# Last 24 side halves in a rebuilt self attention 2, two streams of loads on another queue, and shared rounding in the last pair

**Profile.** How to read it: one execution, slowest core, us unless ns; L and a number is a source line. 1 busy time by engine, 2 the same in 40 slices (tenths; PEclk the granted TensorE clock), 3 DMA queues, 4 the chain that set the end, 5 groups by cost and what they waited for, 6 DMA issues and landing times. The chain is left out here.

```text
span 1866.1 us, 42246 instructions
## 1 busy us (share of the span) xinstructions
PE 1747.8 (94%) x16477; PEld 900.9 (48%) x16477; DVE 1320.2 (71%) x2305; ACT 1131.5 (61%) x1689; POOL 969.3 (52%) x1021
## 2 busy tenths in 40 slices
PE   7989999989999999999999999999999888888898
PEld 3476788866666222222222222222333466666554
DVE  1362877787667999999999999999600364677622
ACT  2180566646633878878778887878877355565311
POOL 1010455539940888888788888888888110000000
PEclk9999999989999999999999999999999999899999
DMA  6002544457775011101110111100010262343000
GB/s 233 0 2 35 128 121 123 115 139 199 199 195 178 17 31 26 27 16 24 26 26 16 25 26 27 23 17 2 18 40 30 66 182 73 107 172 140 2 0 10
DMA packets 93732, 132.42 MB, mean 71 GB/s; under 512 B 9415, under 2 KB 83243, under 8 KB 93180
## 3 DMA queue, kind: packets, MB, share of 16 engines
q1 hardware_dynamic: 92684, 128.39, 25.4%
q10 hardware_dynamic: 864, 1.51, 0.3%
HBM read 89.78 MB, written 38.55 MB: 69 GB/s over the span
## 5 line engine op out<-in xcount | busy, mean ns | idle before, releaser
L1212 DVE TENSOR_REDUCE c_top<-c_ps 128x1 f32<-128x500 f32 x1344 | 815.5, 672 | 44.2 <-PE c_ps L938 37.9
L856 POOL TENSOR_SCALAR c_values<-c_values 125x896 f16<-125x896 f32 x768 | 721.5, 939 | 193.7 <-ACT c_values L1425 148.3
L1425 ACT ACTIVATE c_values<-c_ps 125x896 f32<-125x896 f32 x768 | 665.8, 917 | 173.4 <-PE c_ps L1028 158.9
L1040 PE MATMUL c_ps<-c_values,c_total 125*32 125x448 f32 x3072 | 369.9, 552 | 1.9 <-ACT c_values L1416 1.9
L938 PE MATMUL c_ps<-kx,c_qx 64*128 64x500 f16 x1152 | 285.2, 379 | 13.9 <-DVE c_top L1212 10.1
L1028 PE MATMUL c_ps<-c_qx,kx 64*125 64x448 f16 x1536 | 252.2, 366 | 0.0
L877 PE MATMUL c_ps<-shared_w,c_rows 128*125 128x256 f32 x768 | 183.1, 381 | 0.0
L1028 PEld LDWEIGHTS c_ps<-c_qx,kx 64*125 64x125 f16 x1536 | 105.3, 136 | 122.8 <-ACT c_values L1425 83.4
L877 PEld LDWEIGHTS c_ps<-shared_w,c_rows 128*125 128x125 f32 x768 | 144.9, 189 | 24.1 <-issue 0.2
L954 PE MATMUL c_ps<-kx,x_T 64*128 64x500 f16 x384 | 145.5, 379 | 3.3 <-DVE c_top L1212 3.2
L938 PEld LDWEIGHTS c_ps<-kx,c_qx 64*128 64x128 f16 x1152 | 71.8, 96 | 152.1 <-DVE c_top L1212 136.7
(11 more groups left out here) (282 smaller groups left out, 2167.2 us busy)
## 6 DMA issues: line engine op xcount, KB each, us to landing
c_rows<-in_ctx_T SPq DMA_DIRECT2D x96, 250.0 KB, 4.4
kx<-k_parts SPq DMA_DIRECT2D x192, 93.8 KB, 3.7
v<-c_halves SPq DMA_DIRECT2D x96, 132.8 KB
c_v<-v SPq DMA_DIRECT2D x16, 796.9 KB
k_parts<-c_parts SPq DMA_DIRECT2D x48, 250.0 KB, 2.6
k_T<-c_kback SPq DMA_DIRECT2D x48, 250.0 KB, 7.0
c_kT<-k_T SPq DMA_DIRECT2D x16, 750.0 KB
f_wgu<-in_f_Wgu SPq DMA_DIRECT2D x2, 1408.0 KB, 16.8
```

The lines of the kernel that those rows point to most:

```text
L856: nc.gpsimd.tensor_scalar(probs[:, n % SLOTS], expo[:, n % SLOTS], ROUND_AT, 1.0, ALU.add, ALU.mult).then_inc(s["rounded"], 1)
L1040: last = nc.tensor.matmul(ps[32 * g:32 * g + 32, 3, 0:TOKENS], total[:], expo[:, n % SLOTS, g % 2, :], start=(at == 0), stop=False, skip_g ...
L1212: nc.vector.tensor_reduce(top[:, pair % 2, tile, at:at + 1], ring(n)[:, 0:BLOCK], AX.X, ALU.max)\
L1425: nc.scalar.activation(expo[:, n % SLOTS], ps[0:KP, 4 + 2 * (n % 2):6 + 2 * (n % 2), 0:TOKENS], ACT.Exp, scale=UNSCALE, bias=LN255).then_i ...
```

**Starting point.**

| what | value |
|---|---|
| time, median of 3 runs | 1875.49 us (1870.27 to 1878.4) |
| the profiled execution's own time | 1867.82 us |
| its span | 1866.1 us |
| TensorE busy | 1747.8 us (94%) |
| VectorE busy | 1320.2 us (71%) |
| ScalarE busy | 1131.5 us (61%) |
| GpSimd busy | 969.3 us (52%) |
| granted TensorE clock, mean | 0.985 of full speed |

**Reference program.**

```python
x = _layernorm(x + _L0_attn_ref(x, ...))
x = _layernorm(x + _L0_xattn_ref(x, ctx_2048, ...))   # quantised cross attention over 12000 keys, 16 heads
x = _layernorm(x + _L0_ffn_ref(x, ...))
x = _layernorm(x + _L1_attn_ref(x, ...))              # self attention 2: 16 heads of 16, causal, ALiBi
x = _layernorm(x + _L1_xattn_ref(x, ctx_2048, mask, ...))
x = _layernorm(x + _L1_ffn_ref(x, ...))

# in _L0_xattn_ref: the attention is rounded to steps of its maximum before the value product
attn = softmax(einsum('bhqd,bhkd->bhqk', q, k))
attn = _fq_unsigned(attn, axis=-1)
out = einsum('bhqk,bhkd->bhqd', attn, v)

# in _L1_xattn_ref: keys and values of all 12000 rows; these projections are the "side" work
k = proj(at, Wk, bk, T)
v = proj(at, Wv, bv, T)
```

**Modification.** Phase c0 loses its last 24 side halves, and in the last pair every second tile is rounded by VectorE instead of GpSimd. Phase a1 gets those 24 halves: two before its loop of groups, the others spread over the loop's 20 steps, with their own loads of rows and stores of results on SyncE's queue. The loads of the next stages (four halves of keys and values, the experts' weights) are issued from ScalarE's queue instead. The loop itself is rebuilt: one exponential for a group without accumulated sums, GpSimd adds the negated maximum, the values carry a column of ones so that the sums come out of the value product, the division is done once for each row tile, the transposes come three groups behind and the value products four, and the filler matmuls of the loop are gone.

```diff
-LATE_SIDE_PLACE = "pair", 0
+LATE_PARTS = 4 * SIDE_LATE
...
+SHARED_FROM = (PAIRS - 1) * KT
+
+
+def pool_rounded(n):
+
+    return min(n, SHARED_FROM) + max(0, n - SHARED_FROM + 1) // 2
...
-        elif (what, i) == LATE_SIDE_PLACE and sides:
-            yield "side", sides.pop(0)
...
                 for n in range(PAIRS * KT):
+                    if n >= SHARED_FROM and n % 2 == 1:
+                        continue
                     pool.wait_ge(s["exp"], n + 1)
...
-                    else:
-                        n = place["side", part]
-                        bank, done = ring(n), s["given"]
-                        ring_free(n)
...
-                    pe.wait_ge(s["rounded"], 2 * b + 2)
+                    pe.wait_ge(s["rounded"], pool_rounded(2 * b + 2))
+                    if 2 * b >= SHARED_FROM:
+                        pe.wait_ge(s["rounded_late"], (2 * b - SHARED_FROM) // 2 + 1)
...
+                def round_late(n):
+                    dve.wait_ge(s["exp"], n + 1)
+                    if n >= SLOTS:
+                        dve.wait_ge(s["pv"], (n - SLOTS) // 2 + 1)
+                    nc.vector.tensor_scalar(probs[:, n % SLOTS], expo[:, n % SLOTS], ROUND_AT, 1.0,
+                                            ALU.add, ALU.mult).then_inc(s["rounded_late"], 1)
...
-                        act.wait_ge(s["rounded"], n - SLOTS + 1)
+                        act.wait_ge(s["rounded"], pool_rounded(n - SLOTS + 1))
+                        if n - SLOTS > SHARED_FROM:
+                            act.wait_ge(s["rounded_late"], (n - SLOTS + 1 - SHARED_FROM) // 2)
...
+        raw = sb("a1_raw", [TP, TT, H, HD + 1])
+        inv = sb("a1_inv", [TP, TT, H])
+        lowest = sb("a1_lowest", [TP, 3, 4])
+        shift, expo = sb("a1_shift", [TP, 3, 4, TP]), sb("a1_expo", [TP, 3, 4, TP])
+        turned = sb("a1_turned", [TP, 2, 4, TP])
...
+        def sides_after(g):
+
+            return min(LATE_PARTS, SIDES_FIRST + (g + 1) * LATE_PARTS // SIDE_STEPS)
+
+        def sides_at(g):
+
+            return range(sides_after(g - 1) if g > 0 else SIDES_FIRST, sides_after(g))
...
-                for n in range(4):
-                    load_half(sp, k, n)
-                for i in range(EXPERT_LOADS):
-                    load_expert(sp, k, d, k.experts_loaded, i)
+                def load_unit(m):
+                    if m >= 2:
+                        sp.wait_ge(s["side_given"], 4 * (m - 2) + 4)
+                    at = (SIDE_EARLY + m) * UNIT
+                    sp.dma_start(side_rows[:, m % 2], ctx_src[:, :, at:at + UNIT]).then_inc(side_loaded[m % 2], 16)
+
+                for m in range(2):
+                    load_unit(m)
+                for part in range(LATE_PARTS):
+                    m, kind, half = part // 4, part // 2 % 2, part % 2
+                    unit = SIDE_EARLY + m
+                    if (kind, half) == (0, 0):
+                        continue
+                    sp.wait_ge(s["side_taken"], part + 1)
+                    if kind == 0:
+                        at = unit % HALF_UNITS * UNIT
+                        sp.dma_start(k.k1_T[unit // HALF_UNITS][:, :, at:at + UNIT], side_k[:, m % 2])\
+                            .then_inc(k_stored[m % 2], 16)
+                    else:
+                        if half == 1 and m + 2 < SIDE_LATE:
+                            load_unit(m + 2)
+                        sp.dma_start(k.v1[unit // HALF_UNITS][:, unit % HALF_UNITS * 2 + half, :],
+                                     side_v[:, half].rearrange("p h e -> p (h e)"))\
+                            .then_inc(v_stored[half], 16)
+                for a in range(2):
+                    sp.wait_ge(k_stored[a], SIDE_LATE // 2 * 16)
+                for a in range(2):
+                    sp.wait_ge(v_stored[a], SIDE_LATE * 16)

             @block.gpsimd
             def _(pool):
...
+                for g in range(GROUPS):
+                    pool.wait_ge(s["shifted"], g + 1)
+                    nc.gpsimd.tensor_tensor(shift[:, g % 3], shift[:, g % 3],
+                                            bcast(lowest[:, g % 3, :].unsqueeze(2), [TP, 4, TP]), ALU.add)\
+                        .then_inc(s["lowered"], 1)
...
-                keep_busy(nc, k, ps[:, 7, :], 22)
+                keep_busy(nc, k, ps[:, 7, :], 12)
+
+                def side(part):
+                    m, kind, half = part // 4, part // 2 % 2, part % 2
+                    if part % 4 == 0:
+                        pe.wait_ge(side_loaded[m % 2], (m // 2 + 1) * 16)
+                    if part >= 2:
+                        pe.wait_ge(s["side_taken"], part - 1)
+                    for c in range(C2):
+                        if kind == 0:
+                            last = nc.tensor.matmul(side_bank(part)[:, 0:UNIT],
+                                                    side_w[:, 0, c, half * 128:(half + 1) * 128],
+                                                    side_rows[:, m % 2, c, :], start=(c == 0), stop=(c == C2 - 1),
+                                                    skip_group_check=True)
+                        else:
+                            last = nc.tensor.matmul(side_bank(part)[0:KP, :],
+                                                    side_rows[:, m % 2, c, half * KP:(half + 1) * KP],
+                                                    side_w[:, 1, c, :], start=(c == 0), stop=(c == C2 - 1),
+                                                    skip_group_check=True)
+                    last.then_inc(s["side_given"], 1)
+
+                for part in range(SIDES_FIRST):
+                    side(part)
...
+                for g in range(GROUPS + PRODUCT_AT):
+                    if g < GROUPS:
+                        p = g // 4
+                        if g >= 2:
+                            pe.wait_ge(s["added"], g - 1)
+                        for j in range(4):
+                            h = 4 * (g % 4) + j
+                            last = nc.tensor.matmul(sc[g % 2][:, j * TP:(j + 1) * TP],
+                                                    q_heads[:, h // 8, h % 8, p * TP:(p + 1) * TP],
+                                                    k_T[:, h // 8, p * TP:(p + 1) * TP], start=True, stop=True)
+                        last.then_inc(s["scored"], 1)
+                    i = g - TURN_LAG
+                    if 0 <= i < GROUPS:
+                        pe.wait_ge(s["exp"], i + 1)
+                        if i >= 2:
+                            pe.wait_ge(s["turned_sb"], i - 1)
+                        for j in range(4):
+                            last = nc.tensor.transpose(pt[i % 2][:, j * TP:(j + 1) * TP], expo[:, i % 3, j, :],
+                                                       k.ident[0:TP, 0:TP])
+                        last.then_inc(s["turned"], 1)
+                    i = g - PRODUCT_AT
+                    if i == 0:
+                        pe.wait_ge(s["v_ones"], 1)
+                        pe.wait_ge(s["v_sb"], 1)
+                    if i >= 0:
+                        pe.wait_ge(s["turned_sb"], i + 1)
+                        if i >= 2:
+                            pe.wait_ge(s["raw"], i - 1)
+                        for j in range(4):
+                            last = nc.tensor.matmul(o[i % 2][:, j * (HD + 1):(j + 1) * (HD + 1)],
+                                                    turned[:, i % 2, j, :], v[:, i // 4, 4 * (i % 4) + j, :],
+                                                    start=True, stop=True)
+                        last.then_inc(s["product"], 1)
+                    for part in sides_at(g):
+                        side(part)
+                keep_busy(nc, k, ps[:, 2, :], 6)
+                pe.wait_ge(s["o_rows"], TT)
                 transpose_rows(nc, k, ps[:, 0:2, 0:TOKENS], o_rows).then_inc(s["oT"], 1)
                 keep_busy(nc, k, ps[:, 5, :], 4)
                 pe.wait_ge(s["oT_sb"], 1)
+                pe.wait_ge(s["side_taken"], LATE_PARTS)
                 for t in range(TT):
                     for c in range(C2):
                         last = nc.tensor.matmul(y[:, t, :], o_T[:, c, t * TP:(t + 1) * TP], wo[:, c, :],
...
             def _(act):
+                for n in range(4):
+                    load_half(act, k, n)
+                for i in range(EXPERT_LOADS):
+                    load_expert(act, k, d, k.experts_loaded, i)
                 act.wait_ge(s["qk"], 1)
...
+                for g in range(GROUPS + PRODUCT_AT):
+                    i = g - TURN_LAG
+                    if 0 <= i < GROUPS:
+                        act.wait_ge(s["turned"], i + 1)
+                        if i >= 2:
+                            act.wait_ge(s["product"], i - 1)
+                        nc.scalar.activation(turned[:, i % 2], pt[i % 2].rearrange("p (j t) -> p j t", j=4), ACT.Copy)\
+                            .then_inc(s["turned_sb"], 1)
+                    i = g - PRODUCT_AT
+                    if i >= 0:
```

(146 more changed lines are left out.)

27 lines of the change are left out of this document (6 added, 21 removed).

**Predicted.** TensorE was taken to limit c0's last pair, then TensorE or ScalarE, and TensorE the rebuilt a1 loop. Terms -19 + 10 + 1 gave about -8 us: 1866 us, 8 times in 10 between 1854 and 1882.

**Effect.** Change in run time: +1.7%.

The changed kernel takes 1906.06 us (median of 3 runs, 1900.86 to 1907.26) against 1875.49 us before: ratio 1.0174, 95% interval 1.0142 to 1.0207. It is slower by 31 us.

What follows compares the result with a forecast made beforehand.

Steps and rivals of the forecast that it cites:

- 17 loads at 0.39 us hold ScalarE for 6.6 us: Start of phase a1: issuing the loads costs ScalarE 6.6 us, mostly hidden because TensorE projects and fills meanwhile.
- strongest way to a slower kernel: Phase a1: ScalarE's issues block until earlier transfers drain; q 20 to 25 us late, about 1890 us; slower by over 0.5%: 0.15.
- Gain of about 19 us in the last pair of the first cross attention: Phase c0's last pair: blocks fall from 4.50 to about 3.7 us, 0.8 us less in 22 blocks, 0.5 us in two.
- TensorE's remaining 3.46 us: Last pair of c0: TensorE's time per block without the side half, the new limit unless ScalarE is.
- half of the rounding had to leave GpSimd: Last pair of c0: removing the side half alone leaves GpSimd's 3.99 us as limit; VectorE, idle there, takes half the rounding.
- 10 us more in the rebuilt loop: Phase a1's loop: 31 us of groups, 23 us of halves, 3 us of drain and waits; about 57 against about 47 us.
- 1 us for the closing division: Phase a1: the closing division adds about 1 us.
- TensorE was the limit as forecast: Phase a1's loop: the new ScalarE work is far shorter, so TensorE becomes the limit, 1.9 us a group without fillers.

**Why the prediction was wrong.**

The main cause of the 31 us is a burst of 17 loads, 11.75 MB of keys, values and experts' weights for the next stages, which ScalarE issues ahead of its first work in self attention 2: taking the query, from which the whole phase starts. The kernel after shows ScalarE held by its issues from 1477.06 to 1531.46 us, 54.4 us, and TensorE's first score 46 us later in the phase than before. In the kernel before, with nothing changed but the loads moved to ScalarE, the time rose by 47 us (1918.2 against 1870.7 us), with the same wait of 54 us ahead of the query. In the changed kernel, spreading the loads over ScalarE's later instructions took away 31 us: 47 us came back ahead of the first score, and 18 us were lost behind it.

**The step that failed: 17 loads at 0.39 us hold ScalarE for 6.6 us, and little of it shows.** It measured 54.4 us, and 46 us of them showed. The price of 0.39 us was that of one load of rows of 250 KB in a stretch where the DMA engines were busy for 0.14 of the time. For the burst itself the trace of before had the price, on SyncE's queue, where nobody waited for it. These are its rows:

```profile
1500.02 0.36 SPq L2054 DMA_DIRECT2D c_kT<-k_T  x1
...
1503.05 8.35 SPq L2054 DMA_DIRECT2D c_kT<-k_T  x1
...
1523.33 12.10 SPq L2071 DMA_DIRECT2D f_sgu<-in_f_Sgu  x2
...
1544.37 7.91 SPq L2079 DMA_DIRECT2D f_wd<-in_f_Sd  x3
```

From 1500.02 to 1552.28 us SyncE was held, 52.3 us for the same 17 loads. That issues may wait until earlier transfers have drained was the prediction's strongest way to a slower kernel, with the query 20 to 25 us late and a time of 1890 us: the mechanism was the right one, held for unlikely and sized at half of what it cost. By the end of the last issue some 11.0 of the 11.75 MB had moved, at 213 GB/s: behind the first six, the issues went at the pace of the bytes. With these loads put back on SyncE in the changed kernel, ScalarE was free, but SyncE's own stores waited behind them, and the kernel took 1894.0 us. The Trainium skill, page "DMA: Bandwidth & Descriptors", section "Issuing engines are not separate DMA queues", says that DMAs of all engines end up on the same 16 engines, and that another queue saves only the sequencer's time, usually small beside the transfer. On the first this case agrees (the DMA engines were 0.80 busy in the middle of the burst on either queue). The second, which the page puts as the usual case, did not hold here: the issues held the sequencer for about as long as the bytes took to move, and the measurement decides.

**Gain of about 19 us in the last pair of the first cross attention: right in mechanism, too small.** A block of four tiles was forecast at 3.7 us and takes 3.55 us, against 4.50 us before; the next phase starts 23 us earlier in the trace. TensorE's remaining 3.46 us were nearly reached. That half of the rounding had to leave GpSimd was right: with all of it on GpSimd a block took 4.06 us, and the pair 10.5 us more.

**10 us more in the rebuilt loop and 1 us for the closing division: right within 3 us.** From the phase's first score to its layer norm it took 8.6 us more (62.5 instead of 53.9 us), and TensorE was the limit as forecast, busy 19.17 of 20 us. In a kernel with nine of the loads moved out of the phase it took 7.9 us more.

**What it left out: the 24 halves of side work bring DMA traffic of their own into the stretch where 11.75 MB are loaded.** It shows when loop and loads run together: with the loads spread over ScalarE's later instructions, TensorE waited 12.3 us once for 250 KB of rows and VectorE 19.3 us in three waits for stores, and the change was even with the kernel before (ratio 1.0008). In the kernel as changed, the standstill hides this, since most of the bytes have moved before the loop starts (the DMA engines were 0.27 busy in its first full 20 us, against 0.80 in the burst).

**The sum.** Forecast was -19 + 10 + 1 = -8 us. The two traces give -23 + 46 + 9, and another 8 us behind the phase, 6 of them in the next stage, where the mean granted clock is 0.92 against 0.96. The cause of these 8 us isn't shown. The standstill adds little to them: with the burst alone in the old kernel, the span from the phase's layer norm to the end was 299.7 us, against 297.3 us before. Some of it is variation from one execution to the next: the kernel with all rounding on GpSimd has the same code behind the phase as the changed one and took 301.0 us there against 305.1 us, and the two traces differ by 39 us where the medians differ by 31 us.

**Without the burst.** The other terms of the sum would leave a gain, and none was measured. With four of the 17 loads ahead of the query, four in the loop and nine in the next stage, the phase's layer norm came 18.3 us earlier than in the kernel before, but the next stage took 209.8 us instead of 190.2 us, and the time was 1870.6 against 1871.1 us.

**What to carry to other kernels.**

Price an issue from the rows of the very transfers that are moved, on the queue that issues them now, with the length of each, and not from the median of another load: a queue on which nothing else depends may hide tens of microseconds. Here it paid to issue large prefetches behind the work that starts a phase, a few at a time; check as well what small transfers share the 16 engines with them. And a stage's gain read at its end is not yet a gain of the kernel: one of these kernels reached its norm 18 us earlier and ended at the same time.

**What the runs showed of the hardware.**

Of the loads of 750 and 797 KB issued back to back, the first six took 0.27 to 0.80 us each to issue; the seventh took 8.16, 6.12, 8.35 and 8.77 us in four kernels, on ScalarE's queue (the first two) and on SyncE's (in the last with two loads of rows of 250 KB just ahead of them). Even an 8 KB load (f_wr) held ScalarE for 4.36 us when issued in the burst, and for 0.37 us when issued 3 us behind another load. Whether the limit is one of issues, bytes or packets no run separates.

While nothing ran on TensorE (1500 to 1520 us of the kernel after) the granted clock was 0.50, that is 1.2 GHz, and the first scores after the standstill took 1.81 us instead of 0.95 us for eight. The Trainium skill, page "TensorE: Matmul & The Clock Gate", section "Part 1: The HAM clock gate", says that the clock gate follows how busy TensorE has recently been; the trace agrees in this.

The mean granted clock of the second cross attention differs between kernels whose code there is the same or nearly so (0.92 to 0.96), and fell to 0.86 with nine loads moved into it, where the stage took 19.6 us more: enough to hide a gain of 18 us.
